# Gram matrix of two heads in one product, squared norms on ScalarE

## The diff under test

The queries and keys are put in another order: 96 queries of two heads, then their 96 keys, twice. A piece then has two Gram products, 96 keys by 96 queries of two heads each (the blocks of unlike heads are not used), in place of four. The squared norms are no longer on a diagonal: ScalarE squares each block's three tiles with a running sum along the free dimension, and VectorE adds the sums of 16 blocks. These norms lie in the channel order of the tiles, so eight one-column products on TensorE with a shifted identity move the inverse norms to the partitions where the keys and queries of the Gram matrices need them.

```diff
 def evac_transposed(j, s, first):
     base = b * 128 + j * 16 + 8 * s
     for c in range(8):
         ...
         nc.scalar.activation(qkt[:, c % 2, :], ps[:, TR + c % 2, 0:384], ACT.Copy).then_inc(tr_evac, 1)
+    blk = 2 * j + s
+    blk = blk if isinstance(blk, int) else act.snap(blk)
+    for t in range(ND):
+        act.wait_ge(sq_done, (b * NBLK + j * 2 + s) * ND + t)
+        nc.scalar.activation(sqj[:, :], acc[:, s, t, :], ACT.Square, accum_out=ssq[:, t, at(blk, 1)]).then_inc(sq_done, 1)
...
+def norm_select(b):
+    def pick(o, c0, n, k):
+        pe.wait_ge(A["s"], b + 1)
+        ts = [t for t in range(ND) if t * 128 < c0 + n and c0 < t * 128 + 128]
+        for t in ts:
+            a = 32 + c0 - 128 * t
+            last = mm(o, shift[:, a:a + n], nrm[:, 7, t:t + 1], start=t == ts[0], stop=t == ts[-1])
+        return last
+    for g in range(2):
+        pick(ps[0:96, TR + 1, g:g + 1], 192 * g + 96, 96, g)
+    for h in range(HEADS):
+        last = pick(ps[0:CH, TR + 1, 2 + h:3 + h], 192 * (h // 2) + 48 * (h % 2), CH, h)
+    last.then_inc(A["sel"], 1)
+
 def attn_transpose(b):
     pe.wait_ge(A["rows"], b + 1)
+    pe.wait_ge(band_ready, 1)
+    pe.nop(nofuse=True)
     for h in range(HEADS):
-        last = nc.tensor.transpose(ps[0:96, TR, h * 96:h * 96 + 96], gtmp[:, h, :], ident[0:96, 0:96])
+        last = nc.tensor.transpose(ps[0:CH, TR, h * 96:h * 96 + 96], gtmp[:, h // 2, (h % 2) * CH:(h % 2) * CH + CH],
+                                   ident[0:96, 0:96])
...
     if has_y:
+        norm_select(b - 1)
         attn_transpose(b - 1)
-    mm(ps[0:96, GR, 0:384], zt[:, 0:96], zt[:, 0:384])
+    mm(ps[0:96, GR, 0:192], zt[:, 0:96], zt[:, 0:192])
...
 def gram_mm(j, s, c):
     pe.wait_ge(tr_evac, base + c + 1)
-    for h in range(HEADS):
-        qk = qkt[:, c % 2, h * 96:h * 96 + 96]
-        last = mm(ps[0:96, GR, h * 96:h * 96 + 96], qk, qk, start=False, stop=False, skip_group_check=True)
+    for g in range(2):
+        q, k = qkt[:, c % 2, 192 * g:192 * g + 96], qkt[:, c % 2, 192 * g + 96:192 * g + 192]
+        last = mm(ps[0:96, GR, g * 96:g * 96 + 96], k, q, start=False, stop=False, skip_group_check=True)
     last.then_inc(gr_done, 1)
...
 def attention(b, has_y):
     dve.wait_ge(gr_done, b * 128 + 128)
-    then(nc.vector.tensor_copy(gram[:, :, :].rearrange("p h d -> p (h d)"), ps[0:96, GR, 0:384]), "gram", b)
-    for h in range(HEADS):
-        last = nc.vector.tensor_tensor(gtmp[:, h, :], gram[:, h, :], ident[0:96, 0:96], ALU.mult)
-    then(last, "diag", b)
-    nc.vector.tensor_reduce(nrm[:, 0, :], gtmp[:, :, :], AX.X, ALU.add).then_inc(A["n2"], 1)
+    dve.wait_ge(sq_done, (b * NBLK + NBLK) * ND)
+    nc.vector.tensor_reduce(nrm[:, 0, 0:ND], ssq[:, :, :], AX.X, ALU.add).then_inc(A["n2"], 1)
+    nc.vector.tensor_copy(gram[:, :, :].rearrange("p h d -> p (h d)"), ps[0:96, GR, 0:192]).then_inc(A["gram"], 1)
...
-    for h in range(HEADS):
-        last = nc.vector.tensor_scalar(gtmp[:, h, :], gram[:, h, :], nrm[:, 7, h:h + 1], None, ALU.mult)
+    dve.wait_ge(A["sel"], b + 1)
+    nc.vector.tensor_copy(inv_k[:, :], ps[0:96, TR + 1, 0:2])
+    then(nc.vector.tensor_copy(inv_q[:, :], ps[0:CH, TR + 1, 2:2 + HEADS]), "inv", b)
+    dve.wait_ge(A["gram"], b + 1)
+    for g in range(2):
+        last = nc.vector.tensor_scalar(gtmp[:, g, :], gram[:, g, :], inv_k[:, g:g + 1], None, ALU.mult)
     last.then_inc(A["rows"], 1)
```

More of the change, by code:

```diff
@@ L117, in build @@
         bias = sb0("bias", [128, 5])
-        gram = sb0("gram", [96, HEADS, 96])
-        gtmp = sb0("gtmp", [96, HEADS, 96])
-        nrm = sb0("nrm", [96, 8, HEADS])
+        gram = sb0("gram", [96, 2, 96])
+        gtmp = sb0("gtmp", [96, 2, 96])
+        sqj = sb0("sqj", [128, BLK])
+        ssq = sb0("ssq", [128, 3, NBLK])
+        shift = sb0("shift", [128, 256])
+        nrm = sb0("nrm", [128, 8, 4])
+        inv_k, inv_q = sb0("inv_k", [96, 2]), sb0("inv_q", [CH, HEADS])
         att = sb0("att", [CH, 3, HEADS, CH])
@@ L200, in build @@
         A = {k: sem("at_" + k) for k in [
-            "gram", "diag", "n2", "n", "ne", "r1", "m", "m2", "r2", "s", "rows", "tps", "nq", "mx", "sub", "exp",
-            "sum", "rs", "pad", "ptps", "pt"]}
+            "gram", "n2", "n", "ne", "r1", "m", "m2", "r2", "s", "rows", "tps", "nq", "mx", "sub", "exp",
+            "sum", "rs", "pad", "ptps", "pt", "sel", "inv"]}
+        sq_done = sem("sq_done")
+        shift_ready = sem("shift_ready")
         stats_loaded, tab_loaded, zrow_stored = sem("stats_loaded"), sem("tab_loaded"), sem("zrow_stored")
@@ L516, in _ @@
             nc.gpsimd.memset(mv[:, :, :], 0.0)
+            nc.gpsimd.memset(shift[:, :], 0.0)
             nc.gpsimd.memset(apad[:, :, :], 0.0)
@@ L707, in image @@
                 act.wait_ge(A["n2"], b1)
-                nc.scalar.activation(nrm[:, 1, :], nrm[:, 0, :], ACT.Sqrt).then_inc(A["n"], 1)
+                nc.scalar.activation(nrm[:, 1, 0:ND], nrm[:, 0, 0:ND], ACT.Sqrt).then_inc(A["n"], 1)
             images(act, image)
@@ L795, in _ @@
             pe.wait_ge(band_ready, 1)
+            pe.wait_ge(shift_ready, 1)
             def mm(o, l, r, start=True, stop=True, **kw):
@@ L1008, in _ @@
             images(pe, image)
+            norm_select(NB - 1)
             attn_transpose(NB - 1)
@@ L1108, in _ @@
                     last = nc.vector.tensor_scalar(taps3[k, tap, :], ident[k, k], dwc[k, 3, tap:tap + 1], None, ALU.mult)
+            nc.vector.tensor_copy(shift[:, 32:160], ident[:, :]).then_inc(shift_ready, 1)
             last.then_inc(band_ready, 1)
@@ L1221, in attention @@
[L1221 to L1226, removed]
@@ new lines, in attention @@
+                then(nc.vector.tensor_scalar(nrm[:, 2, 0:ND], nrm[:, 1, 0:ND], EPS, None, ALU.add), "ne", b)
+                then(nc.vector.reciprocal(nrm[:, 3, 0:ND], nrm[:, 2, 0:ND]), "r1", b)
+                then(nc.vector.tensor_tensor(nrm[:, 4, 0:ND], nrm[:, 1, 0:ND], nrm[:, 3, 0:ND], ALU.mult), "m", b)
+                then(nc.vector.tensor_scalar(nrm[:, 5, 0:ND], nrm[:, 4, 0:ND], EPS, None, ALU.max), "m2", b)
+                then(nc.vector.reciprocal(nrm[:, 6, 0:ND], nrm[:, 5, 0:ND]), "r2", b)
@@ new lines, in attention @@
+                then(nc.vector.tensor_tensor(nrm[:, 7, 0:ND], nrm[:, 3, 0:ND], nrm[:, 6, 0:ND], ALU.mult), "s", b)
+                dve.wait_ge(A["sel"], b + 1)
[4 more added lines that the diff above has]
+                    last = nc.vector.tensor_scalar(gtmp[:, g, :], gram[:, g, :], inv_k[:, g:g + 1], None, ALU.mult)
@@ L1231, in attention @@
                 for h in range(HEADS):
-                    last = nc.vector.tensor_scalar(att[:, 0, h, :], ps[0:CH, TR, h * 96 + CH:h * 96 + 96],
-                                                   nrm[0:CH, 7, h:h + 1], tmp_bc[:, h:h + 1], ALU.mult, ALU.mult)
+                    o = h * 96 + (h % 2) * CH
+                    last = nc.vector.tensor_scalar(att[:, 0, h, :], ps[0:CH, TR, o:o + CH],
+                                                   inv_q[:, h:h + 1], tmp_bc[:, h:h + 1], ALU.mult, ALU.mult)
                 then(last, "nq", b)
@@ L1448, in lay_out @@
     a = {"x": np.ascontiguousarray(f["x"]).reshape(ROWS, NPX)}
-    order = np.concatenate([np.arange(CH) + h * CH + part * C for h in range(HEADS) for part in range(2)] + [np.arange(2 * C, 3 * C)])
+    order = np.concatenate([np.arange(2 * CH) + g * 2 * CH + part * C for g in range(2) for part in range(2)] + [np.arange(2 * C, 3 * C)])
     wt = f[_W + "w_qkv"][order].T
```

## What the kernel has to compute

```python
# layer 0, x = group norm of the input
qkv = einsum('oc,bchw->bohw', w_qkv, x)            # 576 channels
qkv = depthwise 3x3 convolution of qkv
q, k, v = split(qkv, 3)                            # each: 4 heads x 48 channels x 16384 pixels
q = q / (sqrt(sum(q*q)) + 1e-12), then / max(norm of that, 1e-12)    # per channel, over the pixels
k = the same
attn = softmax(einsum('bhcn,bhdn->bhcd', q, k) * temperature)        # 48 x 48 per head
out = einsum('oc,bchw->bohw', w_proj, attn @ v)
x = x + out
```

## The kernel as it stood

| | before |
|---|---|
| time, median of 3 | 10375.51 us |
| profiled execution, its time | 10391.02 us |
| profiled execution, its span | 10389.2 us |
| PE busy | 9583.0 us (92%) |
| DVE busy | 8890.2 us (86%) |
| ACT busy | 6168.5 us (59%) |
| Gram matmuls (ps<-qkt) | x8192, 877.7 us busy, mean 252 ns |
| taps on VectorE (L1202) | x3072, 3716.8 us busy, mean 1280 ns |
| mean granted clock of TensorE | 0.968 |

### One profiled run, no edit

How to read it: one execution, slowest core, us unless ns; L and a number is a source line. 1 busy time by engine, 2 the same in 40 slices (tenths; PEclk the granted TensorE clock), 3 DMA queues, 4 the chain that set the end, 5 groups by cost and what they waited for, 6 DMA issues and landing times. The chain is left out here.

```text
span 10389.2 us, 212247 instructions
## 1 busy us (share of the span) xinstructions
PE 9583.0 (92%) x73648; PEld 4526.8 (44%) x73648; DVE 8890.2 (86%) x8728; ACT 6168.5 (59%) x6368; POOL 1655.5 (16%) x1275
## 2 busy tenths in 40 slices
PE   6999989999899899899997499999999999999999
PEld 3544444444444444444443144444444444444444
DVE  6878878778788788787885699999999999999999
ACT  2434334334333343343341399999999999999998
POOL 0000000000000000000000033333333333333333
PEclk9999989999999999999998799999999999999999
DMA  3235545455455454454446444444444444444444
GB/s 103 66 87 163 148 120 166 125 146 161 123 153 157 120 160 138 133 166 116 135 141 199 133 116 116 118 117 118 115 117 117 116 118 115 114 117 118 117 115 110
DMA packets 720004, 1332.77 MB, mean 128 GB/s; under 512 B 106800, under 2 KB 457152, under 8 KB 719120
## 3 DMA queue, kind: packets, MB, share of 16 engines
q1 hardware_dynamic: 717392, 1322.55, 47.2%
q10 hardware_dynamic: 1792, 0.01, 0.0%
q0 software_dynamic: 64, 0.07, 0.0%
HBM read 817.67 MB, written 504.57 MB: 127 GB/s over the span
## 5 line engine op out<-in xcount | busy, mean ns | idle before, releaser
L1202 DVE SCALAR_TENSOR_TENSOR acc<-pbuf,dwc,acc 128x1024 f32<-128x1024 f32 x3072 | 3716.8, 1280 | 742.3 <-ACT acc L662 738.4
L798 PE MATMUL ps<-t0b,w 64*64 64x456 f32 x10656 | 2263.6, 554 | 358.1 <-ACT t0b L731 239.2
L798 PE MATMUL ps<-zb,w3h 64*64 64x456 f32 x10656 | 2245.0, 554 | 0.0
L798 PE MATMUL ps<-zb,w 64*64 64x456 f32 x10656 | 2218.6, 544 | 0.0
L798 PE MATMUL ps<-t2b,w3t 64*64 64x456 f32 x10656 | 2192.8, 544 | 0.0
L1386 DVE SCALAR_TENSOR_TENSOR zb<-t1b,cur,zb 128x1368 f32<-128x1368 f32 x888 | 1633.8, 1840 | 0.0
L1380 DVE SCALAR_TENSOR_TENSOR zb<-xr,cur,ps 128x1368 f32<-128x1368 f32 x888 | 1450.0, 1633 | 191.0 <-PE ps L798 166.8
L798 PEld LDWEIGHTS ps<-t0b,w 64*64 64x64 f32 x10656 | 828.7, 134 | 1640.3 <-issue 1639.4
L747 ACT ACTIVATE t2b<-ps,cur 128x1368 f32<-128x1368 f32 x888 | 1245.3, 1402 | 383.5 <-PE ps L798 382.3
L731 ACT ACTIVATE t0b<-xr,cur 128x1368 f32<-128x1368 f32 x888 | 1347.7, 1518 | 72.4 <-POOL w3t L553 72.4
L798 PEld LDWEIGHTS ps<-zb,w 64*64 64x64 f32 x10656 | 900.0, 134 | 1082.1 <-issue 1081.1
(11 more groups left out here) (164 smaller groups left out, 10117.3 us busy)
## 6 DMA issues: line engine op xcount, KB each, us to landing
xr<-x_scratch SPq DMA_DIRECT2D x740, 342.0 KB, 4.8
x_scratch<-yxa SPq DMA_DIRECT2D x112, 1536.0 KB, 5.8
x_scratch<-yxb SPq DMA_DIRECT2D x224, 384.0 KB, 7.3
sxa<-in_x_dram SPq DMA_DIRECT2D x128, 512.0 KB, 5.7
v_scratch<-acc SPq DMA_DIRECT2D x512, 128.0 KB, 2.5
yxa<-in_x_dram SPq DMA_DIRECT2D x128, 512.0 KB, 6.6
va<-v_scratch SPq DMA_DIRECT2D x128, 512.0 KB, 7.5
xd<-x_scratch SPq DMA_DIRECT2D x740, 85.5 KB
```

The costliest lines, as they stand in the source:

```text
L798: return nc.tensor.matmul(o, l, r, start=start, stop=stop, **kw)
L1202: nc.vector.scalar_tensor_tensor(out=a, in0=pbuf[:, s, t, dy:dy + RB, dx:dx + W], scalar=dwc[:, t, tap:tap + 1], in1=a, op0=ALU.mult, op1= ...
```

## Measured

The edit hardly moved the run time (+0.44%).

The changed kernel takes 10426.01 us (median, 10417.79 to 10432.54) against 10378.34 us (10369.8 to 10385.45) for the kernel before: it is slower, ratio 1.0044 with a 95% interval of 1.0031 to 1.0057.

What follows compares the result with a forecast made beforehand. VectorE was taken to bound the loop in seven images, TensorE the first image and the image ends. Savings of 32 + 28 + 3 less 42 us gave 21 us saved: 10354 us, between 10334 and 10374.

Steps and rivals of the forecast that it cites:

- the seven images with an interleaved projection: Loop blocks of seven of eight images: VectorE closes the loop, so less TensorE work only lengthens its wait; no gain expected.
- The saving of 2.0 us a block: Each block's eight pieces: from 1.01 us to about 0.75 us a piece, limited by ScalarE's copy; 2.0 us saved a block.
- 32 us from the first image: First image, without interleaved projection: TensorE sets the pace, so the block saving counts in 16 blocks, 32 us.
- 28 us saved at the images' ends: Ends of the other seven images: block saving counts twice, in the last piece run and ahead of the last projection; 28 us.
- 0.4 us an image by the smaller clearing product: The smaller clearing product was to save 3 us in all.
- 5.3 us an image added by the selections of the norms: Image ends: eight one-column products at 0.5 us, then a VectorE round trip of about 1.3 us; 42 us added in all.
- Squares at no cost inside ScalarE's idle time: Loop blocks: three added squares of about 1.2 us each on ScalarE, which idles 9.01 us, cost nothing.
- The rival on record: Gap after the last Gram product swallows its saving, selections cost 8 us an image: about 10400 us; slower by over 0.2%: 0.07.

## Review

### Why the prediction was wrong

The prediction was 10354 us (10334 to 10374) with 21 us saved; measured were 10426.01 us, 48 us more than the 10378.34 us before.

The step that failed is the one about the seven images with an interleaved projection: a shorter TensorE section only lengthens TensorE's wait for VectorE's projection add, "so I expect nothing there". The wait did grow, to 2.1 us a block. But after about every second of these waits TensorE's granted clock fell: in the stretch after such a wait it was 0.60, and the first part of the next 1x1 convolution ran mostly at 1.2 GHz instead of 2.4 GHz. VectorE's next taps wait, by way of ScalarE, for exactly this convolution (4.23 us after a slow one, 2.66 us after a fast one), so the loop that VectorE closes became longer from the side of TensorE: 41.74 us instead of 40.15 us in about every second block. 47 such blocks account for 74.2 of the 76.3 us lost inside these images, and the granted clock was 0.59 to 0.62 at the start of each of the 47 and 1.00 at the start of the 44 others. This is the main cause of the measured outcome.

It was shown from both sides. The kernel before with half of its Gram products left out, and nothing added, had 49 long blocks and took 10396.13 us, more than the 10377.58 us with all of them. The changed kernel with one or two unused products put into the wait had no long block at all and a granted clock of 1.00 at the start of each of the 91, and its first layer ended 86 to 88 us earlier. The squares on ScalarE were ruled out: at a fifth of their length the kernel still took 10421.62 us with 48 long blocks. The whole kernel's time came back only with two unused products in each wait and eight more once between the layers: 10326.65 us, 58 us less than the kernel before, since with one or two products alone the second layer, whose code is the same, grew by 52 and 81 us.

In the Trainium skill, "TensorE: Matmul & The Clock Gate", Part 1, says that a clock gate sets TensorE's rate by how busy the engine has been of late, so that activity is what releases the clock. By that rule, taking work from an engine that waits can cost time, and the trace agrees: less work, granted clock 0.60.

The other steps, one by one:

- The saving of 2.0 us a block, from pieces at about 0.75 us: measured 0.745 us a piece and 2.07 us a block of the first image.
- 32 us from the first image: measured 30.0 us, its end included.
- 28 us saved at the images' ends (4.0 us at each), 0.4 us an image by the smaller clearing product, and 5.3 us an image added by the selections of the norms. From the last block's convolution to the next image's, six image ends together changed by +1.0 us, where these terms give about +5. The selections cost 3.0 us (2.00 us of products and 0.96 us of waiting) instead of 5.3, because the sixteen instructions of these small products took 0.125 us each in a row; this term was mis-sized. The clearing product was busy for 0.85 us instead of 1.48. In five of these six ends the last block began with a slow convolution and gave part of its saving back: with two unused products in the wait the same six stretches took 570.8 us instead of 580.7 us.
- Squares at no cost inside ScalarE's idle time: measured, 5.08 us of idle time are left of the 9.01 in a block.
- The rival on record, 10400 us by dearer selections and a gap that swallows savings, had the side right and the cause wrong.

Put together: -30.0 in the first image, +76.3 in the blocks of the others, +1.0 at the ends, and about +2 at the start and the end of the layer make the +49.2 us by which the second layer starts later in the profiled executions.

### What to carry to other kernels

When an engine that sits in a loop with another gets less to do, price the wait that it gets instead: on TensorE look at the granted clock in the stretches after its waits and at what depends on the first matmuls that follow, since they may run at half rate on the critical loop. A saving that only lengthens a wait isn't neutral by itself; in this kernel a single unused product of 1.1 us in the wait was enough to keep the clock up. And compare the parts of a kernel that the edit does not touch before you put a whole kernel's time down to the edit.

### What the runs showed that was not expected

The granted clock fell after about every second wait of 2.1 us, with equal work in between (convolutions of 1.98 and 1.08 us for the same eight instructions, in turn). With waits of 1.1 us and of 0.27 us it never fell in the loop. What decides which of the equal waits it follows was not tried.

The second layer, the same code in every kernel, took 4504.2 us before, 4496.5 us after the change, 4548.0 and 4577.8 us with one and two unused products in the first layer, 4489.8 us with four, and 4484.9 us with two and eight more once between the layers. The last four differ from the changed kernel only in TensorE instructions ahead of that layer's loop, so what matters may be where the loop lies in the code; this is argued and not shown. That the eight extra products went with 93 us less shows that a few instructions that run once can do this. How they act was not measured: longer busy time of the same matmuls at a lower mean granted clock was 43 of the 81 us with two products and 46 of the 52 us with one, waits for TensorE's own instructions the rest. The instruction queue's row on the profile's page does not settle it: 509 packets in the changed kernel as well as with two products, though their second layers differ by 81 us, and 475 with the eight more:

```profile
q8 instruction: 475, 7.78, 0.3%
```

"Runtime: NRT & Kernel Launch" of the Trainium skill, section "Instruction fetch mechanics", says that a taken branch whose target is not in the instructions held at the time forces a fetch before work goes on. That would fit the waits for TensorE's own instructions, 68 (149.1 us) in the slowest second layer and 40 (92.9 us) in the fastest, but with one product there were 64 of 116.4 us, hardly more time than the changed kernel's 110.9 us, in a layer that was 52 us longer. No run here shows the fetch itself.
